# Splitting the PSUM buffer of the weight transposes in two halves

### What is the reference?

```python
def _quantize(w):
    gamma = jnp.mean(jnp.abs(w))
    return jnp.clip(jnp.round(w / (gamma + EPS)), -1.0, 1.0)

def _bitlinear(x, w):
    return jnp.matmul(x, _quantize(w).T)

x1 = _bitlinear(x, w1)          # w1, w2: (5632, 2048), w3: (2048, 5632)
x2 = _bitlinear(x, w2)
hidden = jax.nn.sigmoid(x1) * x2
return _bitlinear(hidden, w3)
```

### Which lines change?

`pwf` becomes two tiles of 1024 columns. The 16 transposes go as two sets of 8, each with its own wait and its own signal, and the copy goes as two copies of 1024 columns. The counts of the two semaphores double.

```diff
-        pwf = _psE("_pwf", [128, 2048], F32)
+        pwf = [_psE(f"_pwf{i}", [128, 1024], F32) for i in range(2)]
...
                 def evacv(j):
-                    s_wt.w(e, j + 1)
-                    if j >= 2:
-                        wref(e, spillref[j - 2])
-                        xdone_wait(e, j - 2)
-                    s_wtv.i(e.tensor_copy(wqT[j % 2][:, :], pwf[:, :]), 1)
+                    for h in range(2):
+                        s_wt.w(e, 2 * j + h + 1)
+                        if h == 0 and j >= 2:
+                            wref(e, spillref[j - 2])
+                            xdone_wait(e, j - 2)
+                        s_wtv.i(e.tensor_copy(
+                            wqT[j % 2][:, h * 1024:(h + 1) * 1024],
+                            pwf[h][:, :]), 1)
...
                         s_q2.w(e, i + 1)
-                        if i >= 1:
-                            s_wtv.w(e, i)
-                        for k in range(KC):
-                            ins = e.matmul(
-                                pwf[:, k * 128:(k + 1) * 128],
-                                wq_sb2[i % 2][:, k * 128:(k + 1) * 128],
-                                idn_sb[:, :], start=True, stop=True)
-                        s_wt.i(ins, 1)
+                        for h in range(2):
+                            if i >= 1:
+                                s_wtv.w(e, 2 * (i - 1) + h + 1)
+                            for k in range(8):
+                                ins = e.matmul(
+                                    pwf[h][:, k * 128:(k + 1) * 128],
+                                    wq_sb2[i % 2][:, (8 * h + k) * 128:
+                                                  (8 * h + k + 1) * 128],
+                                    idn_sb[:, :], start=True, stop=True)
+                            s_wt.i(ins, 1)
```

More of the change, by code:

```diff
@@ L1190, in emit_spill @@
             m, c = items[i]
-            s_wtv.w(e, i + 1)
+            s_wtv.w(e, 2 * (i + 1))
             ins = e.dma_start(wt_hbm[m].ap()[c, :, :], wqT[i % 2][:, :])
@@ L1285, in _ @@
                         if i >= 2:
-                            s_wt.w(e, i - 1)
+                            s_wt.w(e, 2 * (i - 1))
                         s_q2.i(e.tensor_tensor(wq_sb2[i % 2][:, :],
@@ L1340, in _emit_e1 @@
     s_sgA.adv(2 * ni if sg == 0 else 0)
-    for s in (s_q2, s_wt, s_wtv):
-        s.adv(ni if sg == 0 else 0)
+    s_q2.adv(ni if sg == 0 else 0)
+    s_wt.adv(2 * ni if sg == 0 else 0)
+    s_wtv.adv(2 * ni if sg == 0 else 0)
     for s in (s_x1, s_x2, s_sg2, s_h):
```

### Where does the old version spend its time?

One profiled execution on the slowest core, in us unless ns is written; L12 is line 12 of the kernel. 1 busy time (PEld: TensorE's weight loads), 2 busy tenths in 40 slices (PEclk: granted clock), 3 DMA queues, 4 the chain that ended last, 5 costly groups with the idle time before them and its releaser, 6 DMA issues. The chain is left out here.

```text
span 5758.4 us, 58708 instructions; the slowest of 8 cores (5738.1 to 5758.4 us)
## 1 busy us (share of the span) xinstructions
PE 4098.7 (71%) x20688; PEld 1969.0 (34%) x20688; DVE 1838.9 (32%) x2935; ACT 1547.5 (27%) x2098; POOL 288.4 (5%) x509
## 2 busy tenths in 40 slices
PE   2936675767567656765945666667888888798879
PEld 1413332333233323332423333333333333343334
DVE  4453335333533353442154555551000000000000
ACT  5204332333233323330046555651000000000000
POOL 0000000000000000000001000001000100010001
PEclk9965555555555555656967777778999999999999
DMA  6012222222222212214437777774433443444344
GB/s 178 1 24 81 75 68 63 72 72 68 68 68 72 81 55 72 67 50 111 153 146 247 232 237 236 232 230 155 144 132 132 159 148 132 144 147 144 132 152 154
DMA packets 270286, 710.14 MB, mean 123 GB/s; under 512 B 27762, under 2 KB 83058, under 8 KB 247988
## 3 DMA queue, kind: packets, MB, share of 16 engines
q1 hardware_dynamic: 198628, 462.56, 23.6%
q0 software_dynamic: 71376, 243.83, 14.3%
HBM read 619.25 MB, written 102.76 MB: 125 GB/s over the span
## 5 line engine op out<-in xcount | busy, mean ns | idle before, releaser
L1314 PE MATMUL e1s_px<-BB,e1s_t 128*128 128x512 bf16 x5632 | 1341.4, 398 | 158.5 <-DMA e1s_t<-w2qT 119.7
L1314 PEld LDWEIGHTS e1s_px<-BB,e1s_t 128*128 128x128 bf16 x5632 | 562.9, 102 | 900.4 <-issue 339.2
L1430 PE MATMUL e2s_pu<-e2s_w,h_sb 128*128 128x512 bf16 x2816 | 624.6, 386 | 100.6 <-DMA e2s_w<-w3qT 79.4
L944 ACT COPY PT_sb<-ps_pt 128x1024 bf16<-128x1024 bf16 (+7 forms) x384 | 293.1, 763 | 917.3 <-PE ps_pt L659 917.3
L1277 DVE TENSOR_TENSOR h_sb<-e1s_sg,e1s_px 128x512 bf16<-128x512 f32 x176 | 121.1, 688 | 1305.8 <-PE e1s_px L1314 1305.8
L887 DVE TENSOR_REDUCE stat<-ps_sc 128x1 f32<-128x128 f32 (+15 forms) x256 | 330.3, 1290 | 521.6 <-PE ps_sc L785 520.8
L670 PE MATMUL ps_o<-v_sb,PT_sb 128*128 128x128 bf16 x2176 | 272.8, 308 | 252.3 <-ACT PT_sb L944 252.3
L659 PE MATMUL ps_pt<-idn_sb,P_sb 128*128 128x128 bf16 x2176 | 302.9, 310 | 186.3 <-ACT PT_sb L944 159.8
L1243 ACT ACTIVATE e1s_sg<-e1s_px 128x512 f32<-128x512 f32 x176 | 105.1, 597 | 1226.3 <-PE e1s_px L1314 1226.2
L1327 PE MATMUL e1s_pwf<-idn_sb,e1s_wq 128*128 128x128 bf16 x2112 | 208.7, 278 | 316.3 <-DVE e1s_t L1272 303.7
L1430 PEld LDWEIGHTS e2s_pu<-e2s_w,h_sb 128*128 128x128 bf16 x2816 | 278.5, 99 | 446.7 <-issue 125.4
(11 more groups left out here) (161 smaller groups left out, 3286.8 us busy)
## 6 DMA issues: line engine op xcount, KB each, us to landing
gb<-w SPq DMA_DIRECT2D x264, 256.0 KB, 2.8
dump<-w SPq DMA_DIRECT2D x264, 256.0 KB, 2.9
e1s_w<-w SPq DMA_DIRECT2D x66, 1024.0 KB, 7.9
e1s_w<-w POOLq DMA_DIRECT2D x66, 1024.0 KB, 8.9
e1s_t<-w1qT SPq DMA_DIRECT2D x132, 512.0 KB, 3.2
e1s_t<-w2qT POOLq DMA_DIRECT2D x132, 512.0 KB, 3.5
e2s_w<-w3qT POOLq DMA_DIRECT2D x176, 256.0 KB, 2.9
e2s_w<-w3qT SPq DMA_DIRECT2D x176, 256.0 KB, 3.2
```

Of the source, the lines that this page charges most:

```text
L944: e.copy(PT_sb[:, b0 * 128:(b0 + bl) * 128], ps_pt[:, 0:bl * 128]).then_inc(s_pte, 1)
L1314: ins = e.matmul(dst[:, 0:512], wqT[i % 2][:, kc * 128:(kc + 1) * 128], BB3[:, kc, sg * SG:(sg + 1) * SG], start=(kc == 0), stop=(kc == KC ...
L1430: ins = e.matmul(pu[tl * 2 + sub][:, 0:512], h_sb[:, c * 512 + tl * 128: c * 512 + (tl + 1) * 128], w3s[buf(r, c)][:, sub * 512: (sub + 1) ...
```

### What were the times without the change?

| | |
|---|---|
| median of 3 runs | 5878.01 us (5776.77 to 5999.39) |
| profiled execution, its own time | 5759.96 us |
| profiled execution, span of its slowest core | 5758.4 us |
| PE busy over the span | 4098.7 us (71%) |
| DVE busy over the span | 1838.9 us (32%) |
| ACT busy over the span | 1547.5 us (27%) |
| L1327 transposes into `pwf` | 208.7 us busy, idle before them until DVE released `pwf` 303.7 us |
| L1272 copy `wqT` from `pwf`, 132 times | 302.1 us busy, mean 2289 ns |
| L1314 matmuls, 5632 times | 1341.4 us busy, mean 398 ns |
| quantizing stage, from 3036 us to 3932 us | PE busy 587.14 us |

### What was predicted before the run?

It took TensorE and VectorE's turns on one buffer as the bound in the quantizing stage. Saving 1.65 us a chunk, 73 us over 44, gave 5805 or 5704 us by starting point; it took 5770 us, range 5680 to 5860.

### Faster or slower?

New time over old: 0.9802, so faster.

The changed kernel takes 5649.54 us in the median of 10 runs (5639.96 to 5951.27); the kernel before, run beside it, takes 5776.9 us (5759.53 to 6024.95, 10 runs). The ratio is 0.9802, 95% interval [0.9767, 0.9837], or 114 us of 5776.9. In some executions one or both dies are granted less clock and the time is longer; the ratio leaves these out on both sides, and by its time the 5878.01 us at the head of this document, 101 us above the median of ten, was one of them. Six of the ten executions before lie between 5759.53 and 5777.03 us, seven of the ten after between 5639.96 and 5655.13 us; the middles of these two groups, 5766.1 and 5645.8 us, are 120 us apart.

What follows compares the result with a forecast made beforehand.

Steps and rivals of the forecast that it cites:

- TensorE's two pauses per chunk: Quantizing stage: TensorE waits for VectorE to empty the single buffer, 4.28 us before w1 transposes, 2.68 us before w2 transposes.
- a half copy at 1.22 us: VectorE's 1024-column copy, estimated from the 512-column product (0.69 us) and the 2048-column copy (2.29 us).
- 1.65 us a chunk: Quantizing stage: w1 matmuls start at 3509.05 and not at 3510.73, 73 us over 44 chunks.
- The sum: Whole kernel: 73 us off the 5878.01 us median gives 5805 us, off the lowest 5776.77 us gives 5704 us.
- a rival that could cost 91 us: W2 matmuls: shorter, more numerous pauses keep TensorE's clock low, costing 2.06 us a chunk; slower by over 2%: chance 0.04.
- give as much again: TensorE's clock responding to the pauses the other way, gaining as much as the 91 us; no separate chance given.

### Why was the prediction wrong?

**Outcome and main cause.** The changed kernel is 2.0% faster, ratio 0.9802 [0.9767, 0.9837]. The forecast was 73 us less, 5770 us with a range of 5680 to 5860 us; the 5649.54 us measured lie below it. In the changed stage each of 44 chunks has an item of w1, of w2 and of w3: TensorE transposes an item into `pwf`, VectorE copies it out, and TensorE multiplies it by the tokens in 16 matmuls (the w1 matmuls, the w2 matmuls; none for w3). The stage that quantizes the weights lost 113.0 us, from 914.2 to 801.2 us, and the cause has two parts that hang together. First, with `pwf` in two halves, transposes and copy overlap: the stretch from the w2 matmuls to the next w1 matmuls went from 10.45 to 8.55 us a chunk, 82 us over the stage. Second, TensorE was granted its low clock for less of the stage (a share of 0.43, from 0.51), and the w1 matmuls took 4.63 us and not 5.49, another 38 us. A longer wait ahead of the w2 matmuls took 7.5 us back.

**The mechanism was right.** The prediction put the gain on TensorE's two pauses per chunk and on the overlap of transposes with the copy, and said that the w3 transposes and the w2 item's copy give nothing. It estimated a half copy at 1.22 us; the trace has 1217 ns. It forecast 1.65 us a chunk; the stretch lost 1.90 us. It put the end of the w2 item's transposes 8.76 us after the w2 matmuls, and there the trace has it (8.76 us on cores 1 and 7). But it started the w1 matmuls only then, and in the traces they start 0.2 us before the recorded end of the last transpose. So it is in the kernel before (transposes from 3509.07 for 1.87 us, w1 matmuls from 3510.73), and so on core 7 of the changed one:

```profile
3515.14 2.14 PE L1331 MATMUL e1s_pwf<-idn_sb,e1s_wq 128*128 128x128 bf16 x16 [1.25 <-DVE e1s_t L1273]
3517.08 4.25 PE L1317 MATMUL e1s_px<-BB,e1s_t 128*128 128x512 bf16 x16
```

That accounts for most of the 0.25 us, 11 us over 43 chunks, the small part of the miss.

**The early start of the transposes is the larger half.** With the copy made to wait for all 16 transposes, and only the transposes starting after half a copy, the stretch was 8.90 us and the stage 824.7 us. With only the copy starting early it was 9.77 us and the stage 855.0 us. After the transposes VectorE has the next add to do anyway, and reaches the copy about when the transposes end: in the changed kernel the copy started at 3510.42 us, the transposes ended at 3510.52.

**The step that failed: the clock.** The sum held TensorE's clock as it was; the prediction named it only as a rival that could cost 91 us, or "give as much again", and carried no term for it. The runs give that term 38 us. Before, TensorE fell to 1.2 GHz once in every chunk, for 10.1 us on average (10.24 us in 41 or 42 of the 43 chunks counted on each core), and the w1 matmuls ran mostly inside that stretch: 89% of them took over 5 us. After, the low stretch lasted 7.3 us on average (6.83 us in 36 to 39 of 43 chunks, 10.24 us in the others), and 17% took over 5 us. That this comes from the pauses, and not from another cost of the w1 matmuls, was shown by filling the pauses of the old kernel with throwaway matmuls: granted clock 1.00 on core 7, w1 matmuls at 3.62 us, stage 794.7 us on the four cores with a full clock, with no wait of the old kernel shortened.

The Trainium skill, page "TensorE: Matmul & The Clock Gate", section "HAM oscillation — how this bites in real kernels", describes this pattern for waits on DMA: the wait in every tile of a loop drops the clock anew, and the next burst of matmuls starts cold. The trace agrees, with one low stretch per chunk, though the waits here are for VectorE.

**The overlap and the clock are not two separate gains.** With the pauses of both kernels filled with throwaway matmuls, so that the clock stayed high, the split was worth 23.7 us of the stage and not 113. Most of the worth of the overlap is time at the low clock that is hidden or avoided: the transposes it hides take 1.87 us at the low clock and 1.05 us at the high one. (The 23.7 us would be 8 us more without the longer wait for the spill of the w3 item.)

**Why shorter pauses help unevenly is open.** With only the copy starting early (at half of the transposes), the first pause stayed at 4.34 us (4.28 before) and the second went from 2.68 to 1.89 us, and the w1 matmuls still fell from 5.49 to 4.78 us; with only the transposes starting early (at half of the copy) they took 4.91 us although the pauses were shorter. In the old kernel the w1 matmuls of one core grew from 5.38 to 5.77 us over 14 chunks and then fell to 4.09 at once, in the chunk whose low stretch lasted 6.83 us and not 10.24, with the same code in every chunk. So where the clock's return falls within a chunk also depends on how the chunks lie in time, which no run here controlled; that is an inference.

**The start of the sum.** The prediction set its 5770 us between 73 us off the median of three runs, 5878.01 us, and 73 us off the lowest of them, 5776.77 us. The kernel's own level was lower: six of ten executions lie between 5759.53 and 5777.03 us, with 5766.1 us in their middle. From there 73 us would have forecast 5693 us, and the lower bound of 5680 us left 13 us for anything that the sum did not hold. The changed kernel, with seven of ten executions between 5639.96 and 5655.13 us, has its middle at 5645.8 us, 120 us less and 47 us more than forecast: 38 us of the w1 matmuls, 11 us of the stretch ahead of them and 5.9 us outside the stage, less the 7.5 us given back. The 5.9 us were not explained.

**What was given back.** The stretch between w1 and w2 matmuls rose from 0.73 to 0.90 us on average. VectorE's copy waits there for the spill of the w3 item (the DMA that writes the copied item out for the later groups), which still reads the buffer that the copy writes: 58.5 us of such waits in the changed kernel, 29.3 us before, on the slowest cores. The stage moves its data faster, 267 and not 236 GB/s on the same core. No run changed the spill, so how much a third buffer would give was not tried.

### What carries over to other kernels?

Where TensorE and VectorE take turns on one PSUM buffer, splitting it lets each start after half of the other's work; the price was 0.06 us per copy (2.35 us for both halves, 2.29 us for the whole), and the gain is set by what VectorE must do in between, so lay out both engines' order over one full period. The Trainium skill, page "PSUM — Partial Sum Buffer", section "Summary: rules for kernel authors", asks that a read of PSUM beside running matmuls go to a different bank; here each half is a tile of two whole banks, and no run tried halves that share one.
